# Sorting tokens for a top-1 expert layer: scattering the normalised rows into expert order, in place of gathering them through a table of tokens

## The diff under test

The table of tokens, its matmuls and its VectorE steps are gone, and so are the 16 stores of normalised rows to `ln_rows` and the indirect gathers by the table. In their place `layer1` fills a new DRAM array `expert_in` (2,560 rows of 256 floats) with zeros near its start. At its end GpSimd scatters the rows of each of the 16 sequences from on-chip memory into `expert_in` by `row1` and waits for all of them. `experts1` then reads each tile of 128 rows with a plain transfer, in a loop of two tiles on GpSimd.

```diff
@@ stage_layer1, SyncE
+                sp.wait_ge(zero_set, 1)
+                sp.dma_start(prog.expert_in.rearrange("(p n) d -> p n d", p=P),
+                             zeros[:].unsqueeze(1).broadcast_to([P, TILES1 * E1_ROWS // P, D])).then_inc(zeroed, 16)
...
-                    if b is not None and in_range(b - 1) and k == M_UNITS - 1:
-                        sp.wait_ge(v_norm5, b)
-                        sp.dma_start(prog.ln_rows[(b - 1) * T:b * T], prog.kept[:, b - 1, :]).then_inc(kept_stored, 16)
...
-                sp.wait_ge(kept_stored, B * 16)
@@ stage_layer1, TensorE
-                pe.wait_ge(v_tile_hot, 1)
-                for m in range(NG):
-                    pe.wait_ge(v_place_hot, m + 1)
-                    for j in range(G):
-                        ins = nc.tensor.matmul(ps_acc[:, 0:TILES1], place_hot[m % 2][:, j, :], past_edge[:, m * G + j, :],
-                                               start=(m == 0 and j == 0), stop=(m == NG - 1 and j == G - 1))
-                    ins.then_inc(pe_table, 1)
@@ stage_layer1, VectorE
-                nc.vector.tensor_scalar(tile_edge[:], prog.w("tile_no")[0:T], float(E1_ROWS), float(E1_ROWS), ALU.mult, ALU.add)
-                nc.vector.tensor_scalar(tok_one[:], prog.w("tok_id")[0:T], 1.0, None, ALU.add).then_inc(v_tab_consts, 1)
+                nc.vector.memset(zeros[:], 0.0).then_inc(zero_set, 1)
...
                 step(nc.vector.tensor_copy(prog.row1[:], rowf[:]))
-                ve.wait_ge(v_tab_consts, 1)
-                step(nc.vector.tensor_tensor(past_edge[:], rowf[:].unsqueeze(2).broadcast_to([T, B, TILES1]),
-                                             tile_edge[:].unsqueeze(1).broadcast_to([T, B, TILES1]), ALU.is_ge))
-                step(nc.vector.tensor_reduce(tile_of[:], past_edge[:], AX.X, ALU.add))
-                step(nc.vector.scalar_tensor_tensor(place[:], tile_of[:], -float(E1_ROWS), rowf[:], ALU.mult, ALU.add))
...
-                places(0)
-                step(nc.vector.tensor_tensor(past_edge[:], prog.w("tile_no")[0:T].unsqueeze(1).broadcast_to([T, B, TILES1]),
-                                             tile_of[:].unsqueeze(2).broadcast_to([T, B, TILES1]), ALU.is_equal))
-                nc.vector.tensor_tensor(past_edge[:], past_edge[:], tok_one[:].unsqueeze(2).broadcast_to([T, B, TILES1]),
-                                        ALU.mult).then_inc(v_tile_hot, 1)
-                for m in range(1, NG):
-                    places(m)
...
-                ve.wait_ge(pe_table, NG)
-                nc.vector.tensor_copy(table[:], ps_acc[:, 0:TILES1]).then_inc(v_table, 1)
-                ve.wait_ge(v_table, 1)
-                step(nc.vector.tensor_scalar(prog.tile_token[:], table[:], -1.0, 0.0, ALU.add, ALU.max))
@@ stage_layer1, GpSimd
+                g.wait_ge(zeroed, 16)
+                g.wait_ge(v_norm5, B)
+                g.wait_ge(v_count, prog.route1_rows)
+                for b in range(B):
+                    g.indirect_dma_start(prog.expert_in, bass.IndirectOffsetOnAxis(prog.row1[:, b:b + 1], 0),
+                                         prog.kept[:, b, :], None).then_inc(scattered, 16)
+                g.wait_ge(scattered, B * 16)
@@ stage_experts1, GpSimd
-                def gather(t):
-                    s = t % 2
-                    if t >= 2:
-                        g.wait_ge(pe_xt[s], t // 2)
-                    g.indirect_dma_start(xe[s][:], None, prog.ln_rows,
-                                         bass.IndirectOffsetOnAxis(prog.tile_token[:, t:t + 1], 0)).then_inc(rows_in[s], 16)
-
-                for t in range(TILES1):
-                    gather(t)
+                def body(n, last):
+                    for s in range(2):
+                        earlier(g, pe_xt[s], n)
+                        g.dma_start(xe[s][:], prog.expert_in.rearrange("(c p) d -> c p d", p=P)
+                                    [bass.ds(n * 2 + (s - 2), 1)].rearrange("c p d -> p (c d)")).then_inc(rows_in[s], 16)
+
+                run(g, body)
```

More of the change, by code:

```diff
@@ L76 @@
     ("slot_spare", SLOTS0 // T), ("tile_floor", E1 * MAX_E1_TILES), ("tile_no", TILES1), ("prefix_keep", E1 * B),
-    ("place_no", P),
 ]
@@ L180, in host_layout @@
         "tile_no": row(np.arange(TILES1, dtype=np.float32)),
-        "place_no": row(np.arange(P, dtype=np.float32)),
         "prefix_keep": row(np.tile((np.arange(B) > 0).astype(np.float32), E1)),
@@ L258, in __init__ @@
         self.row_token = dram("row_token", [SLOTS0 + N * TOPK, 2], I32)
+        self.expert_in = dram("expert_in", [TILES1 * E1_ROWS, D])
         self.expert_out = dram("expert_out", [TILES1 * E1_ROWS, D])
@@ L261, in __init__ @@
         self.x[3] = self.x_sum[0:N].rearrange("(b t) d -> b t d", t=T)
+        self.route1_rows = 13
         self.row1 = nc.alloc_sbuf_tensor("row1", [T, B], I32)
         self.tile_expert = nc.alloc_sbuf_tensor("tile_expert", [1, TILES1], I32)
-        self.tile_token = nc.alloc_sbuf_tensor("tile_token", [P, TILES1], I32)
         self.packed = nc.alloc_sbuf_tensor("packed_sb", [P, TOTAL], F32)
@@ L1093, in stage_layer1 @@
             sem(n) for n in ("v_top", "v_arg", "v_argf", "v_hot", "v_bf", "pe_count", "v_count"))
-        kept_stored, out_stored = sem("kept_stored"), sem("out_stored")
-        v_tile_hot, v_place_hot, pe_table, v_table = (sem(n) for n in ("v_tile_hot", "v_place_hot", "pe_table", "v_table"))
-        v_tab_consts, v_valid, pe_full = sem("v_tab_consts"), sem("v_valid"), sem("pe_full")
+        zero_set, zeroed, scattered = sem("zero_set"), sem("zeroed"), sem("scattered")
         stats = sbuf("stats", [T, G, 6])
@@ L1166, in stage_layer1 @@
         tile_f = sbuf("tile_f", [T, TILES1])
[L1167 to L1174, removed]
+        zeros = sbuf("zeros", [P, D])
         ps_score = [psum(f"ps_score{k}", [P, 512]) for k in range(2)]
@@ L2079, in _ @@
                 step(nc.vector.tensor_copy(prog.row1[:], rowf[:]))
-                ve.wait_ge(v_tab_consts, 1)
-                step(nc.vector.tensor_tensor(past_edge[:], rowf[:].unsqueeze(2).broadcast_to([T, B, TILES1]),
-                                             tile_edge[:].unsqueeze(1).broadcast_to([T, B, TILES1]), ALU.is_ge))
-                step(nc.vector.tensor_reduce(tile_of[:], past_edge[:], AX.X, ALU.add))
-                step(nc.vector.scalar_tensor_tensor(place[:], tile_of[:], -float(E1_ROWS), rowf[:], ALU.mult, ALU.add))
[L2086 to L2091, removed]
-                places(0)
-                step(nc.vector.tensor_tensor(past_edge[:], prog.w("tile_no")[0:T].unsqueeze(1).broadcast_to([T, B, TILES1]),
-                                             tile_of[:].unsqueeze(2).broadcast_to([T, B, TILES1]), ALU.is_equal))
-                nc.vector.tensor_tensor(past_edge[:], past_edge[:], tok_one[:].unsqueeze(2).broadcast_to([T, B, TILES1]),
-                                        ALU.mult).then_inc(v_tile_hot, 1)
-                for m in range(1, NG):
-                    places(m)
+                assert counted[0] == prog.route1_rows
                 step(nc.vector.tensor_tensor(
```

## The program it belongs to

```python
def _L1_ffn_ref(x, gate_w, gate_b, expert_bias, w1, b1, w2, b2):
    gate_logits = jnp.einsum('bsd,ed->bse', x, gate_w) + gate_b + expert_bias
    top_idx = jnp.argmax(gate_logits, axis=-1)
    out = jnp.zeros_like(x)
    for e in range(NUM_EXPERTS):              # 8 experts, D_FF = 1024
        mask = (top_idx == e)[..., None].astype(x.dtype)
        h = jax.nn.relu(jnp.einsum('bsd,df->bsf', x, w1[e]) + b1[e])
        y = jnp.einsum('bsf,fd->bsd', h, w2[e]) + b2[e]
        out = out + mask * y
    return out
...
x = x + _L1_xattn_ref(_layernorm(x, axis=-1), ctx_1024, ctx_1024, mask_BxSxS2_bk1, ...)
x = x + _L1_ffn_ref(_layernorm(x, axis=-1), ...)
```

## Where the time went without the edit

| what | value |
|---|---|
| time, median of 3 runs (lowest to highest) | 1762.88 us (1758.42 to 1763.41) |
| profiled execution: time, span | 1758.42 us, 1756.6 us |
| PE (TensorE matmul) busy | 1490.4 us, 85% |
| DVE (VectorE) busy | 786.8 us, 45% |
| ACT (ScalarE) busy | 695.9 us, 40% |
| POOL (GpSimd) busy | 453.4 us, 26% |
| stage `layer1` | from about 1028 to 1568 us of the span |
| stage `experts1` | from about 1568 to 1725 us |
| stage `combine1` | from about 1725 us to the end |

### Its profile

One profiled execution on the slowest core, in us unless ns is written; L12 is line 12 of the kernel. 1 busy time (PEld: TensorE's weight loads), 2 busy tenths in 40 slices (PEclk: granted clock), 3 DMA queues, 4 the chain that ended last, 5 costly groups with the idle time before them and its releaser, 6 DMA issues. The chain is left out here.

```text
span 1756.6 us, 30433 instructions
## 1 busy us (share of the span) xinstructions
PE 1490.4 (85%) x11686; PEld 1124.0 (64%) x11686; DVE 786.8 (45%) x2208; ACT 695.9 (40%) x1472; POOL 453.4 (26%) x421
## 2 busy tenths in 40 slices
PE   3989888489988899999999935888699999949991
PEld 2556555256666667888888823555466666639991
DVE  4665663446776432222222215766557666531111
ACT  1543533556566411222222212455655555603330
POOL 0221210001134544666566510111101111001103
PEclk9999998699999999999999967999899999959996
DMA  6423432877786214877787624454577776329992
GB/s 251 129 93 115 142 95 101 145 128 134 130 130 104 80 31 118 194 199 201 200 199 199 147 51 98 99 127 119 97 132 120 126 115 116 67 94 359 339 343 83
DMA packets 253193, 252.42 MB, mean 144 GB/s; under 512 B 117132, under 2 KB 227108, under 8 KB 247556
## 3 DMA queue, kind: packets, MB, share of 16 engines
q1 hardware_dynamic: 210052, 221.13, 50.0%
q0 software_dynamic: 40128, 26.86, 8.5%
q10 hardware_dynamic: 2880, 2.62, 0.4%
HBM read 195.73 MB, written 54.58 MB: 142 GB/s over the span
## 5 line engine op out<-in xcount | busy, mean ns | idle before, releaser
L2678 PE MATMUL cross_ps_score<-cross_q,cross_k 128*128 128x250 f32 x1024 | 221.8, 374 | 0.8 <-DVE cross_q L3098 0.8
L2678 PEld LDWEIGHTS cross_ps_score<-cross_q,cross_k 128*128 128x128 f32 x1024 | 194.4, 190 | 23.4 <-DVE cross_q L3098 1.0
L3107 DVE TENSOR_TENSOR cross_prob<-cross_act_,cross_ps_score 128x250 f32<-128x250 f32 x128 | 53.2, 416 | 266.7 <-ACT cross_act_ L2821 266.7
L3186 POOL DMA_INDIRECT x_sum<-cross_ye,cross_token x64 | 129.3, 2020 | 81.1 <-ACT cross_ye L2827 69.0
L2848 DVE TENSOR_REDUCE cross_nmax<-cross_ps_score 100x2 f32<-100x722 f32 x128 | 111.7, 901 | 66.3 <-PE cross_ps_score L2455 66.0
L1674 ACT ACTIVATE layer_parts<-layer_ps_prob 128x400 f32<-128x400 f32 (+1 forms) x192 | 96.8, 507 | 105.2 <-PE layer_ps_prob L1490 102.7
L2708 ACT ACTIVATE cross_prob<-cross_ps_prob 128x400 f32<-128x400 f32 (+1 forms) x192 | 96.2, 507 | 91.8 <-PE cross_ps_prob L2488 90.9
L2690 PE MATMUL cross_ps_prob<-cross_val,cross_prob 128*125 128x256 f32 x512 | 115.8, 379 | 0.0
L2821 ACT ACTIVATE cross_act_<-cross_ps_score 128x250 f32<-128x250 f32 x128 | 48.5, 379 | 166.1 <-PE cross_ps_score L2678 166.1
L2690 PEld LDWEIGHTS cross_ps_prob<-cross_val,cross_prob 128*125 128x125 f32 x512 | 93.5, 188 | 12.8
L3176 POOL DMA_INDIRECT cross_xe<-ln_rows,cross_token x64 | 79.2, 1237 | 79.5 <-PE cross_ps_misc L2664 55.3
(11 more groups left out here) (414 smaller groups left out, 2981.7 us busy)
## 6 DMA issues: line engine op xcount, KB each, us to landing
experts_w<-in_w SPq DMA_DIRECT2D x40, 1024.0 KB, 7.2
k_stack<-mixer_part SPq DMA_DIRECT2D x32, 541.5 KB, 4.0
cross_k<-in_wg SPq DMA_DIRECT2D x32, 512.0 KB, 6.1
cross_k<-in_wu SPq DMA_DIRECT2D x32, 512.0 KB, 7.5
cross_val<-in_wd SPq DMA_DIRECT2D x32, 512.0 KB
layer_stacks<-k_stack SPq DMA_DIRECT2D x32, 270.8 KB, 5.2
cross_k<-k_stack SPq DMA_DIRECT2D x27, 270.8 KB
mixer_ctx<-in_ctx_t POOLq DMA_DIRECT2D x16, 361.0 KB, 3.7
```

Source lines behind the costliest of these rows:

```text
L2678: ins = nc.tensor.matmul(ps_pre[m][:, side, 0:CAP], w[s][:, k, m * P:(m + 1) * P], xt[s][:, k, :], start=(k == 0), stop=(k == KD - 1))
L3186: g.indirect_dma_start(prog.x_sum, bass.IndirectOffsetOnAxis(token[:, 2 * e + t:2 * e + t + 1], 0), ye[s][:, t, :], None, compute_op=ALU.a ...
```

## Timing with the edit

New time over old: 1.0053, so slower.

| what | before | after |
|---|---|---|
| time, median (lowest to highest) | 1761.24 us (1758.42 to 1763.41), 5 runs | 1770.34 us (1769.07 to 1772.64), 5 runs |
| ratio to the kernel before | | 1.0053, 95% interval 1.0040 to 1.0067 |
| time of the profiled execution, span | 1758.42 us, 1756.6 us | 1773.58 us, 1771.5 us |

The change made the kernel slower by 9.1 us, between 7.0 and 11.8 by the interval (1761.24 x 0.0040 and x 0.0067). The profiled executions lie further apart than the medians, 14.9 us by their spans, because before's was its fastest run and after's, at 1773.58 us, was above the highest of the five.

The account below looks back on a forecast made before the run. It took the serial stretch between routing result and first expert tile as the bound: 12.7 us later, less 1 for the first tile and 0.5 for stores, about +11.5 on 1762.9, so 1774.5 us, range 1767 to 1781.

Parts of the forecast that it names:

- The bound: Between routing result and first expert tile: this serial stretch loses the table's 10.5 us and gains 16 one-by-one scatters.
- The step between scatters: GpSimd's scatter issue, priced from the last stage's gathers: 1.29 us each, 15 x 1.29 = 19.4 us to the last start.
- The start of the first scatter: After the routing: GpSimd starts the first scatter at 1555.3 us, with `row1` ready at 1555.05.
- The tail: After the last scatter starts at 1574.7: 3.5 us to land, 2.5 us for the barrier, expert stage at 1580.7.
- The first tile: Start of the expert stage: plain read instead of indices gives back at most about 1 us, limited by its first weights.
- The dropped stores: SyncE's queue: 16 dropped stores free 0.3 us each, perhaps 1 us in all, 0.5 in the sum.
- The fill of zeros: Early in the 540 us stage, SyncE's queue empty: the 2.6 MB zero fill costs nothing.
- The strongest other way: Ending no slower, about 1762 us: attention gains 0.5 us per sequence, scatters 4.5 us; chances 0.03 faster, 0.06 within 0.3%.

## Review

### Why the prediction was right, and which of its terms was off

The main cause of the slowdown is that GpSimd issues the 16 scatters one after the other, at 1.30 us a step, at a point where every other engine waits for the stage to end. With only 8 of the 16 scatters the kernel took 1759.18 us, a ratio of 0.9999 to the kernel before, where all 16 make it 1.0053. The scatters add 23.2 us between the row numbers and the expert stage; the table of tokens that they replace was worth 9.3 us there, and taking that table out of the old kernel made it 9.3 us faster (1759.59 to 1750.25 us). The difference is 13.8 us, of which about 4.7 came back elsewhere (2 to 7 by the interval of the measured time). It is the issuing and not the moving of the bytes: while the scatters went out, the DMA engines were busy for a share of 0.27, at 75 GB/s, and the stretch from the last issue to the next stage got only 0.66 us shorter with half of the scatters gone.

Point by point:

- **The bound: the serial stretch between the routing result and the first expert tile.** Right. The stretch from the row numbers to the stage's first transfer went from 13.12 to 26.96 us, and TensorE stood idle for 33.4 us ahead of the stage's first product, where it had been 8.7.
- **The step between scatters, taken from the last stage's gathers at 1.29 us.** Right: 15 steps took 1576.69 - 1557.14 = 19.55 us, 1.30 each. Reading a new transfer's cost off a neighbour of the same shape, on the same engine, was what made the sum good.
- **The start of the first scatter.** The prediction let it start 0.25 us after the row numbers were written. It started 1557.14 - 1556.16 = 0.98 us after, a miss of 0.7 us whose cause no run separates.
- **The tail: 3.5 us to land and 2.5 us for the barrier, 6.0 from the start of the last issue.** It was 6.26 us, and 5.60 behind eight scatters. In all the stretch grew by 13.8 us where 12.7 were forecast.
- **The first tile: at most 1 us back, as the weights come in beside the rows.** Right in what sets the limit, and 0.3 us over its bound: 1.3 us came back, in this pair of traces and on average over the seven kernels traced. The rows came 3.0 us quicker than by the indirect gather (2.7 us against 5.7), but the first product then waited 2.19 us for the weights. These were there 5.1 us after their issue, sooner than the 7.2 us, the middle value of all the weights' loads, on which the bound rested. In the Trainium skill, "DMA: Bandwidth & Descriptors", section "Anatomy of one DMA — SWDGE (gpsimd) path", a transfer issued by GpSimd costs about 2.0 us plus its bytes over 436e3 per us, by estimate 2.3 us for the 128 KB of a tile. The traces of the four kernels that read the first tile plainly have 2.6 to 3.1 us from issue to use, 0.3 to 0.8 above it.
- **The dropped stores: 0.3 us of queue each, "perhaps 1 us in all", and 0.5 in the sum.** This term was mis-sized. Sixteen slots of 0.3 us are 4.8 us, and the prediction let nearly all of it vanish in a queue that it took to be early, without a row for that. The masked attention, from its first residual sum to the row numbers, took 282.9, 283.9 and 282.9 us in the three traced kernels with the stores, and 281.2, 279.9, 279.3 and 280.5 us in the four without: 3.0 us less on average, 0.19 a store. Each store stood, with its wait for the normalised rows, ahead of a load of keys, and held it back by 0.5 to 0.6 us. TensorE's score products then waited for those loads for 4.2 us, and for 1.0 in the changed kernel; with the stores alone taken out of the old kernel they waited 0.9 us, and with the stores put back into the changed kernel 4.2 again. Taking them out made the old kernel 1.8 us faster and putting them back made the changed one 1.6 us slower, neither clear of its interval, so how much of the 3 us reaches the end is open.
- **The fill of zeros costs nothing.** No trace shows a cost: up to the masked attention the stage took 240.0 to 242.6 us with one fill, 242.9 with two and 242.9 to 244.1 without. With a second fill of the same size behind the first the kernel took 1772.77 us, a ratio of 1.0073 (1.0053 to 1.0092) against 1.0053 (1.0040 to 1.0067), 3.5 us more with overlapping intervals, so the times do not exclude a cost of a few us.
- **The strongest other way**, the freed queue giving back 8 us and the scatters going out every 1.0 us, happened in its first part with 3.0 of the 8 us and not at all in its second: the 0.30 us between two scatters stood in every row.

Put together: 13.84 - 1.34 from the first tile - 3.0 from the stores = 9.5 us, where 9.1 us (7.0 to 11.8) were measured. The forecast's terms summed to 12.7 - 1 - 0.5 = 11.2 us, given as about 11.5. The stretch came out 1.1 us above its term, the first tile gave back 0.3 more and the stores 2.5 more, so part of the good fit is luck: a term too small on the losing side met two too small on the other. The forecast of 1774.5 us also stood on 1762.9 us, the median of three runs, where five give 1761.24.

That 9.5 lies so near 9.1 is luck in part, too, as two differences are left out of the sum that nearly cancel. Behind its first expert product the kernel ran 182.7 to 183.0 us in the four traces of the scattering kernels and 181.7 to 182.4 in the three of the others, 0.8 us more on average. And ahead of the masked attention stage `layer1` was 1.6 us shorter on average (242.0 against 243.6), in part by one trace of the four that lies at least 2.4 us below the others. No run separates these two from the spread between executions.

### What to carry to other kernels

Count the indirect transfers that have to be issued after the last datum they depend on, and price them at the step between issues of a like transfer in the same trace: here 16 of them, for 1.6 MB, held all engines for over 20 us, while a small table built on VectorE and TensorE cost 9.3 us, and its gathers, but for the first, hid behind the expert products. When a change also drops a cheap transfer from a queue that works in order, look at what stood behind it before calling its slot free. Here 16 slots of 0.3 us, each with a short wait ahead of it, stood in front of loads that TensorE came to wait for, and 3.0 us came back in the traces where 0.5 had been allowed.

### What the runs showed of the hardware that was not expected

- The first 32 products of the expert stage ran at a granted clock of 0.71 in the kernel before and 0.57 in the one after (a mix of the 1.2 and 2.4 GHz levels), with TensorE idle before them. Here are the stretch, its length, the busy times of PE, PEld, DVE, ACT and POOL, the granted clock, the busy share of the DMA engines and the GB/s, first before, then after:

```profile
1574.90:1580.30 5.40, 5.36 (x34) 5.36 (x35) 0.00 (x0) 1.16 (x5) 0.74 (x1) 0.71 0.84 316
```

```profile
1588.50:1595.00 6.50, 6.45 (x34) 6.48 (x35) 0.00 (x0) 1.14 (x4) 0.00 (x0) 0.57 0.84 335
```

  It looks like a cost of the longer idle time, but does not follow it. The old kernel with the stores taken out, whose TensorE stood idle for 8.8 us ahead of the stage as against 8.7 before, took 6.44 us for these products at 0.58, while the changed kernel with the stores put back took 5.85 behind 33.8 us. Over the seven traces they took 5.30 to 6.46 us; 32 such products of a later tile took 3.73.

- Stretches whose code is the same differ between executions by as much as a change like this one is worth: the stage `layer1` began at 1027.94 us in the trace before and at 1034.77 in the trace after, and between 1024.06 and 1029.82 in those of the other five kernels, with the same code ahead of it. Only stretches that begin and end near the change could be laid side by side.
